# Router products of the sorted groups: weights stationary, tokens moving, rows made one step later

## The edit

`raw_logits` now keeps the router's weights as the stationary operand (padded with zeros to 64 columns, `wr_wide`) and moves the 394 tokens through it; a second product of 2 columns gives the sums of squares. ScalarE copies the 66 x 394 result to `raw_T` near the end of the step. In the next step, behind `scores(0)`, TensorE transposes it in four pieces (`turn_logits`, into `var_bank`), and VectorE copies them to `raw` behind `maxima(1)`. The first eight routing operations, which need `raw`, move from four slots of phase 0 to its last two; ScalarE's `row_scales` moves behind the exponential of the first normalization; the ranks of phase 2 move from `xc_bank` to `var_bank`.

```diff
                     def raw_logits():
                         pe.wait_ge(sq2_ready, t)
-                        for n in range(CHUNKS):
-                            s = (n // 2) * N + START[n % 2]
-                            nc.tensor.matmul(xc_bank[0:C, RAW * n:RAW * n + 2 * E], xc2[:, s:s + C],
-                                             wr_block[:, :], start=True, stop=True)
-                            last = nc.tensor.matmul(xc_bank[0:C, RAW * n + 2 * E:RAW * n + RAW],
-                                                    stat2[:, s:s + C], mean_halves, start=True, stop=True)
-                        last.then_inc(logits_done, 1)
+                        nc.tensor.matmul(xc_bank[0:D, 0:T], wr_wide[:, :], xc2[:, :], start=True, stop=True)
+                        nc.tensor.matmul(xc_bank[D:D + 2, 0:T], mean_halves, stat2[:, :], start=True, stop=True)\
+                            .then_inc(logits_done, 1)
...
+                    def turn_logits():
+                        pe.wait_ge(raw_T_ready, t - 1)
+                        wait(pe, xnT_ready, last_quad(t + 1))
+                        before_batch, before_phase = sorting(t - 1)
+                        if before_phase == 2:
+                            pe.wait_ge(router_vec, VEC * before_batch + BASES)
+                        for n in range(CHUNKS):
+                            s = (n // 2) * N + START[n % 2]
+                            last = nc.tensor.transpose(var_bank[0:C, (D + 2) * n:(D + 2) * n + D + 2], raw_T[:, s:s + C],
+                                                       identity[0:D + 2, 0:D + 2])
+                        last.then_inc(logits_turned, 1)
...
                     def rank_rows():
                         pe.wait_ge(router_vec, VEC * batch + COUNTED)
-                        to = xc_bank[0:C, RANK_AT:RANK_AT + (BATCH + 1) * PAIRS].rearrange("p (q c) -> p q c", c=PAIRS)
+                        wait(pe, xnT_ready, last_quad(t + 2))
+                        to = var_bank[0:C, RANK_AT:RANK_AT + (BATCH + 1) * PAIRS].rearrange("p (q c) -> p q c", c=PAIRS)
...
                     if att:
                         scores(0)
+                    if turned:
+                        turn_logits()
                     if ln1:
                         pe.wait_ge(h_lo_ready, t + 2)
-                        wait(pe, logits_ready, t - 1)
-                        before_batch, before_phase = sorting(t - 1)
-                        if before_phase == 2:
-                            pe.wait_ge(router_vec, VEC * before_batch + BASES)
+                        if t - 2 >= SPARSE:
+                            pe.wait_ge(logits_ready, t - 1)
+                        else:
+                            wait(pe, raw_T_ready, t - 1)
...
+                    if ln2 and t - 1 < SPARSE:                       # ScalarE, behind h_hi
+                        act.wait_ge(logits_done, t)
+                        wait(act, logits_turned, t - 1)
+                        nc.scalar.copy(raw_T[:, :], xc_bank[0:D + 2, 0:T]).then_inc(raw_T_ready, 1)
...
-                PLACE = (((0, 2), (2, 4), (4, 6), (6, 8)), ((8, 10), (10, 12), (12, 14), (14, 17)),
+                PLACE = (((0, 0), (0, 0), (0, 4), (4, 8)), ((8, 10), (10, 12), (12, 14), (14, 17)),
...
                     if att:                                          # VectorE
                         maxima(0)
                         maxima(1)
+                    if 0 <= t - 2 < SPARSE:
+                        dve.wait_ge(logits_turned, t - 1)
+                        u = t - 2
+                        turned = var_bank[0:C, 0:(D + 2) * CHUNKS].rearrange("p (n c) -> p n c", c=D + 2)
+                        nc.vector.tensor_copy(raw[:, u // BATCH % 2, u % BATCH, :, 0:2 * E], turned[:, :, 0:2 * E])
+                        nc.vector.tensor_copy(raw[:, u // BATCH % 2, u % BATCH, :, 2 * E:RAW], turned[:, :, D:D + 2])\
+                            .then_inc(logits_ready, 1)
...
-                    if ln2:
+                    if ln2 and not rows_of:
                         dve.wait_ge(logits_done, t)
-                        if phase == 2:
-                            dve.wait_ge(rank_done, batch + 1)
-                        if rows_of:
-                            nc.vector.tensor_copy(raw[:, (t - 1) // BATCH % 2, (t - 1) % BATCH, :, :],
-                                                  xc_bank[0:C, 0:RAW * CHUNKS].rearrange("p (n c) -> p n c", c=RAW))\
-                                .then_inc(logits_ready, 1)
```

More of the change, by code:

```diff
@@ L92, in vit_block_program @@
         wr_sb = sb("wr_sb", [P, E])
-        wr_block = sb("wr_block", [P, 2 * E])
+        wr_wide = sb("wr_wide", [P, D])
+        wr_block = wr_wide[:, 0:2 * E]
+        raw_T = sb("raw_T", [D + 2, T])
         br_sb = sb("br_sb", [P, CHUNKS, 2, E])
@@ L213, in vit_block_program @@
         logits_done = sem("logits_done")
+        raw_T_ready, logits_turned = sem("raw_T_ready"), sem("logits_turned")
         logits_ready = sem("logits_ready")
@@ L457, in step @@
                     rows_of = t - 1 < SPARSE
+                    turned = 0 <= t - 2 < SPARSE
                     batch, phase = sorting(t)
@@ L550, in normed_logits @@
                                                     xn2_store[:, t - 1 - SPARSE, s:s + C],
-                                                    wr_block[:, :], start=True, stop=True)
+                                                    wr_block, start=True, stop=True)
                         last.then_inc(logits_done, 1)
+                    def turn_logits():
[9 more added lines that the diff above has]
+                        last.then_inc(logits_turned, 1)
                     def rank_rows():
                         pe.wait_ge(router_vec, VEC * batch + COUNTED)
-                        to = xc_bank[0:C, RANK_AT:RANK_AT + (BATCH + 1) * PAIRS].rearrange("p (q c) -> p q c", c=PAIRS)
+                        wait(pe, xnT_ready, last_quad(t + 2))
+                        to = var_bank[0:C, RANK_AT:RANK_AT + (BATCH + 1) * PAIRS].rearrange("p (q c) -> p q c", c=PAIRS)
                         nc.tensor.matmul(to, before, pair_count[:, :, :], start=True, stop=False)
@@ L779, in step @@
                         exponent()
-                    if phase == 0:
-                        row_scales(batch)
                     if att:
@@ L807, in step @@
                             .then_inc(rstd1_ready, 1)
+                    if phase == 0:
+                        row_scales(batch)
                     if ln2 and t - 1 >= SPARSE:
@@ L924, in _ @@
                 done(nc.vector.memset(qk_block[:, :], 0.0))
-                done(nc.vector.memset(wr_block[:, :], 0.0))
+                done(nc.vector.memset(wr_wide[:, :], 0.0))
                 done(nc.vector.memset(w_tok[P - BLOCK:P, :, :], 0.0))
@@ L952, in set_up_experts @@
                         a, b = D * half, D * half + D
-                        nc.vector.tensor_scalar(wr_block[a:b, half * E:half * E + E], wr_sb[a:b, :], gamma[a:b, :], None, ALU.mult)
+                        nc.vector.tensor_scalar(wr_wide[a:b, half * E:half * E + E], wr_sb[a:b, :], gamma[a:b, :], None, ALU.mult)
                     nc.vector.tensor_tensor(br_full[0:C, :, :, :].rearrange("p c a e -> p (c a) e"),
@@ L980, in place @@
                     square = [C, BATCH, PIECES, PIECES]
-                    bases = xc_bank[0:C, RANK_AT:RANK_AT + BATCH * PAIRS].rearrange("p (q c) -> p q c", c=PAIRS)
-                    total = xc_bank[0:C, RANK_AT + BATCH * PAIRS:RANK_AT + (BATCH + 1) * PAIRS]
+                    bases = var_bank[0:C, RANK_AT:RANK_AT + BATCH * PAIRS].rearrange("p (q c) -> p q c", c=PAIRS)
+                    total = var_bank[0:C, RANK_AT + BATCH * PAIRS:RANK_AT + (BATCH + 1) * PAIRS]
                     for r in range(first_step, end):
@@ L1269, in step @@
                             .then_inc(xnT_ready, 1)
-                    if ln2:
+                    if ln2 and not rows_of:
                         dve.wait_ge(logits_done, t)
-                        if phase == 2:
-                            dve.wait_ge(rank_done, batch + 1)
-                        if rows_of:
-                            nc.vector.tensor_copy(raw[:, (t - 1) // BATCH % 2, (t - 1) % BATCH, :, :],
-                                                  xc_bank[0:C, 0:RAW * CHUNKS].rearrange("p (n c) -> p n c", c=RAW))\
-                                .then_inc(logits_ready, 1)
[L1278 to L1281, removed]
+                        nc.vector.tensor_tensor(logits[:, t - 1 - SPARSE, :, :, :],
+                                                xc_bank[0:C, 0:2 * E * CHUNKS].rearrange("p (c a e) -> p c a e", a=2, e=E),
+                                                br_full[0:C, :, :, :], ALU.add).then_inc(logits_ready, 1)
                     if phase == 2:
```

## What the kernel has to compute

```python
h = tok(x)                                   # patches, E = 64, plus a class token
h = h + attention(layernorm(h))
# mixture of experts on layernorm(h):
mu = mean(x); var = mean((x - mu)**2)
xn = (x - mu) * rsqrt(var + EPS) * gamma + beta
logits = einsum('bsd,de->bse', xn, Wr) + br  # D = 64, E = 8
top_vals, top_idx = top_k(logits, 2)
w = softmax(top_vals)
y = sum over e of w_full[e] * (gelu(xn @ W1[e] + b1[e]) @ W2[e] + b2[e])
```

## The kernel as it stood

| what | before |
|---|---|
| time, median of 3 | 821.1 us |
| profiled execution / its span | 822.9 / 821.0 us |
| busy over the span: TensorE matmul, VectorE, ScalarE, GpSimd | 718.8, 559.6, 535.6, 421.7 us |
| busy in 150 to 250 us: TensorE, VectorE, ScalarE, GpSimd | 97.14, 79.40, 65.69, 66.03 us |
| busy in 250 to 350 us: the same | 96.89, 80.23, 63.62, 62.36 us |
| granted TensorE clock, 60 to 450 us | 1.00 |
| granted TensorE clock, 480 to 560 us | 0.73 |

### Its profile

How to read it: one execution, slowest core, us unless ns; L and a number is a source line. 1 busy time by engine, 2 the same in 40 slices (tenths; PEclk the granted TensorE clock), 3 DMA queues, 4 the chain that set the end, 5 groups by cost and what they waited for, 6 DMA issues and landing times.

```text
span 821.0 us, 18102 instructions
## 1 busy us (share of the span) xinstructions
PE 718.8 (88%) x5542; PEld 435.0 (53%) x5542; DVE 559.6 (68%) x1633; ACT 535.6 (65%) x1654; POOL 421.7 (51%) x474
## 2 busy tenths in 40 slices
PE   6999999999999999999999784796979879897971
PEld 3456565565555656556555462354646546554650
DVE  2566678787787877877888864464757657665762
ACT  1476765766766666665776652484959768795970
POOL 0200101375666665574766765054746656564774
PEclk9999999999999999999999955898989999998995
DMA  9658767566563744535543112968586795858540
GB/s 350 251 212 179 246 154 246 151 215 190 163 241 134 266 174 146 234 137 175 208 147 118 38 44 61 202 147 211 138 213 141 195 220 131 202 142 210 134 107 18
DMA packets 97764, 141.44 MB, mean 172 GB/s; under 512 B 51572, under 2 KB 87541, under 8 KB 93685
## 3 DMA queue, kind: packets, MB, share of 16 engines
q1 hardware_dynamic: 76437, 114.97, 45.6%
q10 hardware_dynamic: 9456, 14.32, 7.6%
q0 software_dynamic: 11776, 11.00, 5.0%
HBM read 123.60 MB, written 18.55 MB: 173 GB/s over the span
## 4 chain that ended last, share of the span: by engine, by line
PE 44%; SPq 20%; DVE 16%; DMA 6%; issue 5%; ACT 5%; POOL 1%; POOLq 0%; DVEq 0%; ACTq 0%
PE psum L471 10%; SPq L373 6%; SPq L407 6%; SPq L406 6%; PE psum L510 6%; PE psum L496 5%; PE psum L607 4%; DMA block_pair<-pair_weights 3%; PE psum L484 3%; DVE nmax L1190 2%; DMA out_sorted<-sorted_result,block_rows 2%; PE psum L539 2%; PE psum L541 2%; ACT probs L764 2%; PE psum L622 2%
## 5 line engine op out<-in xcount | busy, mean ns | idle before, releaser
L1443 POOL DMA_INDIRECT out_sorted<-sorted_result,block_rows x176 | 171.2, 973 | 132.1 <-DVE sorted_result L1331 86.0
L1418 POOL DMA_INDIRECT sorted_rows<-rows_all,row_at x192 | 198.5, 1034 | 60.7 <-issue 58.9
L471 PE MATMUL psum<-xt,tok_w_sb 128*64 128x392 f32 x768 | 154.2, 512 | 6.6 <-DMA xt<-x_in 6.6
L1430 POOL TENSOR_TENSOR h_store<-hidden_hi,hidden_lo 128x394 f32<-128x394 f32 x32 | 32.8, 1025 | 175.7 <-DVE hidden_lo L1290 130.9
L865 ACT ACTIVATE pair_gelu<-psum,block_pair 128x128 f32<-128x128 f32 x352 | 97.7, 374 | 28.6 <-PE psum L682 27.5
L755 ACT ACTIVATE probs<-psum,nmax 99x197 f32<-99x197 f32 x256 | 107.2, 430 | 9.9 <-DVE nmax L1190 9.8
L1190 DVE TENSOR_REDUCE nmax<-psum 99x2 f32<-99x394 f32 x128 | 69.0, 559 | 30.4 <-PE psum L484 29.9
L496 PEld LDWEIGHTS psum<-mats_sb,probs 99*99 99x99 f32 x512 | 54.1, 173 | 56.8 <-ACT probs L764 35.6
L1341 DVE TENSOR_SCALAR normed<-block_rows 128x128 f32<-128x128 f32 x176 | 49.2, 283 | 45.4 <-DMA block_pair<-pair_weights 45.1
L1307 DVE SCALAR_TENSOR_TENSOR weighted<-psum,b_sb,wb 128x394 f32<-128x394 f32 x64 | 40.2, 628 | 57.7 <-PE psum L662 46.4
L496 PE MATMUL psum<-mats_sb,probs 99*99 99x99 f32 x512 | 70.2, 272 | 8.9 <-ACT probs L764 8.2
(11 more groups left out here) (185 smaller groups left out, 1514.1 us busy)
## 6 DMA issues: line engine op xcount, KB each, us to landing
xt<-x_in SPq DMA_DIRECT2D x31, 2352.0 KB, 9.4
block_pair<-pair_weights SPq DMA_DIRECT2D x176, 129.5 KB
wb<-w_rows ACTq DMA_DIRECT2D x16, 788.0 KB, 9.4
block_rows<-sorted_rows SPq DMA_DIRECT2D x176, 34.0 KB
sorted_rows<-rows_all,row_at POOLq DMA_INDIRECT x192
out_sorted<-sorted_result,block_rows POOLq DMA_INDIRECT x176, 2.8
xt<-x_in SPq DMA_DIRECT2D x3, 784.0 KB, 6.3
out_dense<-result ACTq DMA_DIRECT2D x7, 197.0 KB, 6.1
```

The costliest lines, as they stand in the source:

```text
L471: last = nc.tensor.matmul(tok_bank[D * half:D * half + D, 0:2 * PATCHES], tok_w_sb[:, c, :], xt[p][:, c, half, :], start=(c == 0), stop=(c ...
L1418: nc.gpsimd.indirect_dma_start(sorted_rows, bass.IndirectOffsetOnAxis(row_at[:, u // BATCH, r:r + 1], 0), rows_all[:, u, m, :], None).then ...
L1443: nc.gpsimd.indirect_dma_start(out_sorted, bass.IndirectOffsetOnAxis(block_rows[s][:, ID:ID + 1].bitcast(u32), 0), sorted_result[s][:, :], ...
```

## Expected

The prediction took TensorE, all but full, to set the first loop's pace by its queue order. A gain of 11 us over 24 steps against 6 us on 12 steps gave about 5 us less: 816 us, between 808 and 823 us.

## Measured

Run time went up by 2.8%.

The changed kernel takes 844.9 us, median of four executions (839.31 to 846.75); the kernel before took 821.2 us beside it. The ratio is 1.0279, with a 95% interval of 1.0226 to 1.0332: the change makes the kernel 2.8% slower, 23.7 us.

The account below looks back on a forecast made before the run.

Parts of the forecast that it names:

- strongest way to the other side: First loop: stalls take in nothing, TensorE's extra 0.1 us counts in 24 steps, late routing costs 6 us; about 829 us.
- two new router products: End of step: two products with 394 moving columns replace sixteen taking 1.41 us; sized by four embedding records at 0.81 us.
- stalls that were to take in the transposes: TensorE's waits for the probabilities, 6.4 us visible in 300 us, can take in the work moved behind scores(0).
- gain of 0.45 us in each of 24 steps: First loop: the other side of the routing costs gains about 0.45 us in 24 steps, 11 us.
- earlier start of the attention output: Step's end on TensorE: weigh(1), scores(0) and the row maxima should start about 0.6 us earlier.
- four new transposes of the router result: TensorE behind scores(0): counted as eight transposing records at 88 ns each, 0.70 us.
- 0.1 us of extra work per step: TensorE's work per step: hardly falls, estimated 0.1 us more; what changes is where it lies.
- late routing: Phase 0, last two slots: eight routing operations of about 0.4 us ahead of the last probabilities; 0.5 us per step.
- wait of the ranks in phase 2: Phase 2: the ranks wait for the xnT copy; 0.5 us per step, within 6 us for 12 steps including phase 0.
- ScalarE's new copy of the router result: ScalarE ahead of the squares: a copy of about half a microsecond fits its idle 2.56 us.
- wait of 0.59 us for the products: VectorE loses this wait and a copy of 0.23 us, and gets two small copies behind the maxima.

## Review

### Why the prediction was wrong

It forecast 816 us, between 808 and 823 us, and faster. The changed kernel took 844.9 us, against 821.2 us before. Even its strongest way to the other side gave only 829 us, since it kept the same price for the router products.

**The main cause: the two new router products don't overlap.** The prediction gave them 0.81 us together, by the embedding, whose two products of 64 stationary columns each go to different halves of the output partitions. The second router product has only 2 stationary columns beside a first of 64. In the changed kernel the two ran one behind the other, 1.56 us, longer than the 1.41 us of the sixteen short products that they replace. When the second was padded to 33 columns, with nothing else changed, they took 0.69 us and the kernel 825.3 us (823.8 us for the kernel before beside it) against 844.9 us; with 32 columns they took 1.58 us and the kernel 840.9 us. Beside a first product of 64 columns, then, the second overlapped with 33 columns and not with 32 or 2. What sets the boundary between 32 and 33 is open: no row of a trace shows it.

**The stalls that were to take in the transposes were not there.** The prediction took 6.4 us of visible waits for probabilities in 300 us as room for displaced work, and a gain of 0.45 us in each of 24 steps from it. In a step without routing, TensorE of the kernel before is busy 13.81 us of 13.81 us; there is no room, and what TensorE gets more to do makes the step longer by as much: 14.40 us in the changed kernel, 0.59 us more, against 0.61 us from the distances in TensorE's timeline. The steps in which a batch's routing begins are as full (13.87 us of 13.89), and the next ones too (13.88 of 13.88). Only the third and fourth step of a batch had idle time, 1.07 us of 16.32 and 0.65 us of 14.28, and these grew by 0.39 and 0.45 us all the same. An earlier start of the attention output would have shortened the step only if something had waited for it.

**The transposes were sized too high.** The four new transposes of the router result were put at 0.70 us, eight records of 88 ns. They are four records and take 0.37 us. That error lay on the other side and kept the loss down: the forecast of 0.1 us of extra work per step had a first term too small by 0.75 us and a second too large by 0.33 us.

**The late routing was seen and sized too low.** The first eight routing operations of a batch moved to the end of the first of its four steps (phase 0), and the prediction put 0.5 us on each of these six steps. Moved alone into the kernel before, it lengthened most phase-0 steps by 1.0 to 1.1 us (13.89 to 14.89 us), because four of the eight operations, 0.4 us each, stand ahead of the last normalization of probabilities and TensorE waits 0.74 us for its result. The kernel with that move alone took 836.9 us against 823.8 us, more than six such steps make, and in its trace (833.1 us) TensorE's granted clock fell twice at the end of such a step, to 0.50 at the lowest; what the executions without a trace lost beyond that is open. In the kernel with the second product padded to 33 columns the first five phase-0 steps take 1.2 to 1.4 us more than before the change, and most others 0.2 to 0.45 us less. Over the first 25 steps of the profiled executions that is about 8 us more in six steps and about 8 us less in nineteen; so it ends level with the kernel before and not ahead of it.

**The wait of the ranks in phase 2 was sized too high.** The wait of the row ranks for VectorE's copy of `xnT` in the third step of a batch was put at 0.5 us in six steps. Between 150 and 450 us of the changed kernel TensorE waited for it 0.2 us in all, once, and the phase-2 steps grew by about 0.4 us, less than those without routing.

**What held:** ScalarE's new copy of the router result cost nothing in the step looked at (0.48 us, with 1.37 us idle ahead and 0.95 us behind it), and VectorE lost its wait of 0.59 us for the products. But a wait of an engine that isn't the bottleneck was worth nothing: VectorE waited 1.13 us for the attention output instead.

The two losses don't add up simply, as a step that waits for VectorE hides some of TensorE's extra work: padding the second product shortened the steps without routing by 0.89 us (14.40 to 13.51) and a phase-0 step by 0.27 us (15.39 to 15.12 us). In such a step the attention output behind the padded products waited 0.44 us for VectorE's copy of `probsT`:

```profile
343.63 0.89 PE L515 MATMUL psum<-probsT,xnT 98*64 98x197 f32 x8 [0.44 <-DVE probsT L1231]
```

The unprofiled executions of the changed kernel took 844.0 to 846.75 us at mean clocks of 0.928 to 0.931, the profiled one 839.3 us at 0.936; where those 5 us lie is open.

### What to carry to other kernels

When two products on TensorE are to overlap, look in the trace whether the second starts with the first, and if it doesn't, try to give the narrower one more stationary columns by padding: 33 in place of 2 beside the other's 64, 31 columns that nobody reads, won 19.6 us here (844.9 to 825.3, timed apart; 15.6 us between 32 and 33 columns, timed side by side). Before you count on stalls to take in moved work, measure busy time over one whole step of the kind in question: here an average over steps of different kinds put idle time where there was none. And when work of another engine is moved late in a step, look at what stands behind it in that queue: here TensorE was full, and the 0.99 us by which its last transposes came late made the step longer by 0.99 us.

### What the runs showed of the hardware

- Beside a product of 64 columns at the other half of the output partitions, one of 33 columns started at the same time (66.30 and 66.30 us), one of 32 or 2 columns 0.80 or 0.81 us later. Both have 394 moving columns in f32.
- Four transposes of 66 x 99 in f32 are four records in 0.37 us, one each, where one product in f32 (the first router product) is two records.
- With only the late routing moved, about half the clock (0.50 to 0.56) was granted for several microseconds inside the loop after a stretch with 0.95 us of idle TensorE in 5 us. It happened in two of the six phase-0 steps of that trace, the other time behind a gap of 0.75 us; in the kernel with the padded product TensorE was idle 1.19 us of a phase-0 step of 15.12 us and kept the full clock, so such a gap doesn't always lead to it.
